# Attention stage: second parts before the statistics, loads between two transpositions, maxima turned amid the value products

## The diff under test

Four moves, all in the first stage; no computation is added or left out. On SyncE the loads due in a unit are issued between its two transpositions and not ahead of the first. On TensorE the wait for `r` and the turning of the maxima stand between the products with `pth` and those with `ptl`, and not ahead of both. On VectorE the subtraction that makes `pl` stands ahead of the statistics of `r`.

```diff
+                loads_till(-1)
                 for u in range(UNITS):
-                    loads_till(u - 1)
                     need(sp, pv_ready, u - 1)
                     sp.wait_ge(ph_done, u + 1)
                     sp.dma_start(pth[u % 2][:, :, :], ph[u % 2][:, :], transpose=True).then_inc(pth_in[u % 2], 16)
+                    loads_till(u - 1)
                     sp.wait_ge(pl_done, u + 1)
                     sp.dma_start(ptl[u % 2][:, :, :], pl[u % 2][:, :], transpose=True).then_inc(ptl_in[u % 2], 16)
...
+                def turn_maxima(u):
+                    t = tile_of(u - 4)
+                    if t is not None:
+                        pe.wait_ge(r_done, t + 1)
+                    if u < UNITS:
+                        pe.wait_ge(max_done, u + 1)
+                        if u == 0:
+                            projected("values", 0, 0)
+                        pe.transpose(MT, mx[u % 2][:, :], c["ident"][:, :]).then_inc(mt_ready, 1)
...
-                    t = tile_of(n - 2)
-                    if t is not None:
-                        pe.wait_ge(r_done, t + 1)
-                    u = n + 2
-                    if u < UNITS:
-                        pe.wait_ge(max_done, u + 1)
-                        if u == 0:
-                            projected("values", 0, 0)
-                        pe.transpose(MT, mx[u % 2][:, :], c["ident"][:, :]).then_inc(mt_ready, 1)
                     if 0 <= n < UNITS:
...
                         for got_in, turned, parts_of in ((pth_in, pth, (0, 1, 2)), (ptl_in, ptl, (0, 1))):
+                            if turned is ptl:
+                                turn_maxima(n + 2)
                             pe.wait_ge(got_in[n % 2], 16 * (n // 2 + 1))
...
                         ins.then_inc(pv_ready, 1)
+                    else:
+                        turn_maxima(n + 2)
...
                         dve.tensor_tensor(r[t % 2][:, :], PROJ, rows_in[(t // 4) % 2][:, t % 4, :], ADD).then_inc(r_done, 1)
+                    u = n + 1
+                    if 0 <= u < UNITS:
+                        dve.wait_ge(ph_done, u + 1)
+                        need(dve, ptl_in[u % 2], 16 * (u // 2))
+                        dve.tensor_tensor(pl[u % 2][:, :], prob[u % 2][:, :], ph[u % 2][:, :], SUB).then_inc(pl_done, 1)
+                    t = tile_of(n - 2)
+                    if t is not None:
                         dve.wait_ge(r_done, t + 1)
                         dve.bn_stats(stats[:, :], r[t % 2][:, :]).then_inc(st_done, 1)
                         dve.wait_ge(st_done, t + 1)
                         dve.nop(nofuse=True)
                         dve.bn_aggr(mv[t % 2][:, :], stats[:, :]).then_inc(mv_done, 1)
-                    u = n + 1
-                    if 0 <= u < UNITS:
-                        dve.wait_ge(ph_done, u + 1)
-                        need(dve, ptl_in[u % 2], 16 * (u // 2))
-                        dve.tensor_tensor(pl[u % 2][:, :], prob[u % 2][:, :], ph[u % 2][:, :], SUB).then_inc(pl_done, 1)
```

## What the kernel has to compute

```python
def _cross_attn(seq, ctx, Wq, Wk, Wv, Wo):      # 16 heads of 16
    Q, K, V = _heads(seq @ Wq), _heads(ctx @ Wk), _heads(ctx @ Wv)
    scores = jnp.einsum('bqhd,bkhd->bhqk', Q, K) * scale
    probs = jax.nn.softmax(scores, axis=-1)
    return jnp.einsum('bhqk,bkhd->bqhd', probs, V).reshape(B, S, D_MODEL) @ Wo

initial, remaining = hidden_states[:, :256], hidden_states[:, 256:]
comp = relu(initial @ W1 + b1) @ W2 + b2        # mean of each 4 rows: 64 keys
remaining_out = _cross_attn(remaining, comp, Wq, Wk, Wv, Wo)
initial_out = _causal_self_attn(initial, Wq, Wk, Wv, Wo)
...
x = _layernorm(x + _L0_attn_ref(x, ...))
```

## The kernel as it stood

| | |
|---|---|
| runs, us | 1738.58, 1738.43, 1741.18 (median 1738.58) |
| the profiled execution | 1743.39 us, span 1741.4 us |
| busy share | PE 88%, PEld 79%, DVE 70%, ACT 53%, POOL 33% |
| mean granted TensorE clock | 0.932 |
| 80 to 180 us (first stage) | PE 94.67, DVE 86.44, ACT 59.38, POOL 58.93 us busy of 100; clock 0.88; DMA 0.82 |
| 180 to 280 us (first stage) | PE 92.51, DVE 85.11, ACT 58.77, POOL 58.16 us busy of 100; clock 0.85; DMA 0.80 |

### Its profile

One profiled execution on the slowest core, in us unless ns is written; L12 is line 12 of the kernel. 1 busy time (PEld: TensorE's weight loads), 2 busy tenths in 40 slices (PEclk: granted clock), 3 DMA queues, 4 the chain that ended last, 5 costly groups with the idle time before them and its releaser, 6 DMA issues. The chain is left out here.

```text
span 1741.4 us, 35810 instructions
## 1 busy us (share of the span) xinstructions
PE 1538.9 (88%) x13586; PEld 1382.0 (79%) x13586; DVE 1218.3 (70%) x2439; ACT 923.2 (53%) x1530; POOL 575.3 (33%) x681
## 2 busy tenths in 40 slices
PE   3899999899881999998599998999989999899995
PEld 2798888887870999998488887888878888788874
DVE  3698797897883888887546657666576665666655
ACT  3565564564642666764355534555345553455533
POOL 0166475564664344444211112111122101211121
PEclk9798796897995899999799999999999999999997
DMA  4687696886963655552222331223412234122340
GB/s 117 120 161 133 142 171 138 144 149 132 168 120 100 217 163 158 169 167 75 64 52 53 61 87 40 64 54 61 87 40 64 54 61 87 40 50 44 61 75 25
DMA packets 376521, 172.79 MB, mean 99 GB/s; under 512 B 321182, under 2 KB 364831, under 8 KB 376224
## 3 DMA queue, kind: packets, MB, share of 16 engines
q1 hardware_dynamic: 366944, 145.24, 40.5%
q0 software_dynamic: 9408, 25.27, 4.5%
HBM read 65.21 MB, written 29.44 MB: 54 GB/s over the span
## 5 line engine op out<-in xcount | busy, mean ns | idle before, releaser
L1742 ACT ACTIVATE c_prob<-c_ps_s,c_nmax 128x128 f32<-128x128 f32 (+7 forms) x64 | 74.5, 1164 | 201.1 <-DVE c_nmax L2011 201.1
L2087 DVE TENSOR_TENSOR c_hl<-c_sq,c_hh 128x512 fp32r<-128x512 f32 x128 | 88.3, 690 | 78.7 <-ACT c_hh L1782 78.7
L1869 PE MATMUL c_ps_o<-c_vh,c_pth 128*128 128x256 f16 x544 | 123.4, 274 | 16.3 <-issue 11.4
L498 ACT ACTIVATE a_prob<-a_ps_s 128x1024 f32<-128x1024 f32 x80 | 82.0, 1025 | 88.5 <-PE a_ps_s L680 88.5
L922 DVE TENSOR_REDUCE a_mx<-a_ps_s 128x16 f32<-128x1024 f32 (+2 forms) x80 | 97.4, 1218 | 41.3 <-PE a_ps_s L622 29.4
L1689 POOL TENSOR_TENSOR c_ve<-c_mv,g_eps 128x1 f32<-128x1 f32 x64 | 27.4, 428 | 296.2 <-DVE c_mv L2081 296.2
L1706 POOL TENSOR_TENSOR c_fve<-c_fmv,g_eps 128x4 f32<-128x4 f32 x16 | 5.1, 317 | 359.7 <-DVE c_fmv L2060 359.7
L1870 PE MATMUL c_ps_o<-c_vl,c_pth 128*128 128x256 f16 x544 | 122.9, 274 | 0.0
L90 PE MATMUL c_ps_s<-c_xh,c_eh 128*128 128x512 f32 (+3 forms) x320 | 120.4, 376 | 2.7 <-DVE c_el L2027 1.5
L2011 DVE TENSOR_REDUCE c_nmax<-c_ps_s 128x1 f32<-128x128 f32 (+7 forms) x64 | 81.8, 1285 | 55.4 <-PE c_ps_s L1859 55.4
L1463 POOL DMA_INDIRECT x<-b_x,b_ids x78 | 78.5, 1006 | 115.4 <-DVE b_x L1426 100.5
(11 more groups left out here) (333 smaller groups left out, 5438.7 us busy)
## 6 DMA issues: line engine op xcount, KB each, us to landing
b_w<-in_mw1b_dram SPq DMA_DIRECT2D x39, 514.0 KB
b_xin<-routed SPq DMA_DIRECT2D x39, 258.0 KB, 3.1
a_raw<-in_xT_dram SPq DMA_DIRECT2D x32, 256.0 KB, 3.4
a_rows<-in_x_dram SPq DMA_DIRECT2D x16, 512.0 KB, 4.5
c_x<-x SPq DMA_DIRECT2D x16, 512.0 KB, 4.2
out_dram<-c_r POOLq DMA_DIRECT2D x16, 512.0 KB, 3.4
raw_w<-in_mw_dram SPq DMA_DIRECT2D x8, 512.0 KB
routed<-t_pad SPq DMA_DIRECT2D x9, 258.0 KB, 2.6
```

What stands on the lines that cost most here:

```text
L1869: pe.matmul(out, pth[u % 2][:, at + t, :], vh[:, t, :], start=t == 0, stop=False)
```

## On the chip

The edit cost 0.69% of the run time.

| | before | after |
|---|---|---|
| median of eight runs, us | 1740.86 | 1751.85 |
| ratio, 95% interval | | 1.0069 [1.0049, 1.0089] |
| the profiled execution, us (span) | 1743.39 (1741.4) | 1748.40 (1746.3) |
| mean granted TensorE clock | 0.932 | 0.931 |
| last subtraction of the first stage starts at | 510.95 us | 516.64 us |

The kernel became 0.69% slower, about 12 us. One execution of the kernel before took 3306.87 us, which the ratio leaves out. The profiled execution of the changed kernel was one of its quicker ones, and that of the kernel before one of its slower ones, so the two traces are only 4.9 us apart; that difference is there already when the first stage ends (516.64 - 510.95 = 5.7 us), and the stages behind it are as before.

What follows compares the result with a forecast made beforehand. The prediction took the gain in the first stage, some 480 of 1741 us with TensorE and VectorE nearly full, as bounded by waits. Gains of 3 + 3 less 2 made 4 us: 1738.6 - 4 = 1734.6 us, range 1727 to 1745 us.

Steps and rivals of the forecast that it cites:

- The loads, counted as zero: SyncE, first stage: loads move from the wide gap before the first transposition to the narrow one before the second; 0 us.
- The early subtraction, counted as 3 us of gain: VectorE, first stage: second parts come 0.63 us earlier; over ten TensorE waits at most 6 us, counted as 3 us.
- the gain is bounded by the waits that end there: First stage: no instruction is removed, only waits can shrink; TensorE's were 10.5 us for second parts, 4.7 for the residual sum.
- The sum, 3 + 3 - 2: First stage: 3 us from earlier second parts, 3 from the residual sum's wait, less 2 for later maxima; 4 us gained.
- The turning amid the products, counted as +3 - 2 us: TensorE, first stage: of 4.7 us waiting for the residual sum 3 us gained; maxima turned 0.61 us later, 2 us lost.
- the shift behind the scaled copy: First stage: shift starts 0.60 us behind the copy, slack used up; 0.05 us lost in some 40 tight units, 2 us.
- The way to the slow side: First stage: loads delay second parts over 0.63 us, maxima come 0.25 us late in 40 units; 1747 us, slower chance 0.28.

## Afterwards

### Why the prediction was wrong

The main cause of the 0.69% is the place of the loads. With the loads put back ahead of the first transposition and all else changed, the kernel took 0.9978 of the time before; with them between the two, 1.0069. They cost 0.91%, some 16 us.

- **The loads, counted as zero: the step that failed.** The prediction said that they move from the wide gap into the narrow one, spare the first parts and stand ahead of the tighter ones, and called that a draw. The direction of both halves was right: TensorE's wait for the first parts went from 4.8 to 0.3 us, that for the second parts from 10.5 to 21.8 us. But there were only 4.8 us to spare and more than twice as much to lose. A load of 256 or 512 KB takes SyncE about 0.6 us to issue, and 34 of the 80 second transpositions went out more than 0.3 us late, 27 us in all. Issuing is the smaller part: with loads of 16-byte pieces in the same place and the real ones ahead of both transpositions the kernel lost 0.34%, with the real ones between 1.33%, both against the kernel with only the subtraction early.
- **The landing behind a load.** In the changed trace the time from issue to landing is known for 40 second transpositions, all of even-numbered units: 3.3 us in the mean with no load straight ahead (7 of them), 4.4 us behind one (24), 6.0 us behind two (8) and 6.3 us behind three (1). The seven are few: of the kernel before the 40 of the odd-numbered units are known, with no load straight ahead, and they took 4.0 us. So the growth of the median from 3.7 to 4.4 us compares different units. The same units with small loads in that place took 3.9 us where one real load had stood and 4.7 us where two had. In the kernel before the first transposition showed the growth already, with its 80 landings: 3.8, 4.3 and 5.4 us behind none, one and two; it has more slack and seldom made TensorE wait. These landings could have been read before the change was timed. The Trainium skill, "DMA: Bandwidth & Descriptors", section "Queues, rings and completion order", says that SyncE and ScalarE each have a ring of their own on every DMA engine and that a ring's descriptors are taken in order. The landings of 4.4 and 6.0 us behind one and two loads agree with it.
- **The early subtraction, counted as 3 us of gain.** The direction was right and the size was off: making the second parts ahead of the statistics, and nothing else, gave 12 us (0.69% of 1737 us), 0.9931 [0.9908, 0.9954]. The term was built from the waits of TensorE alone, on the premise that the gain is bounded by the waits that end there. These fell by 8.4 us, from 10.5 to 4.4 us for the second parts and from 4.8 to 2.5 us for the first. In the trace about half of the shorter stage is less idle time of TensorE, and the other half is less busy time for the same matmuls: 418.0 in place of 430.2 us, at a granted clock of 0.88 in place of 0.86 over the stage, and of 0.93 in place of 0.85 between 180 and 280 us. That the shorter gaps raised the clock is argued and not shown.
- **The sum, 3 + 3 - 2.** It treated the moves as independent. They are not: with the loads between the transpositions the early subtraction is worth nothing that shows (1.0063 with it, 1.0056 without), and 12 us without them. That the issuing and the bytes of the loads fill just the time that the early subtraction frees is the reading that fits.
- **The turning amid the products, counted as +3 - 2 us.** The wait for the residual sum fell from 4.7 to 0.4 us, as predicted. The cost was too small: alone the move made the kernel 0.35% slower, 5 to 6 us, and on top of the early subtraction 0.47%. The prediction priced only the shift behind the scaled copy. Which wait carries the rest is not shown: ScalarE's wait for the turned maxima rose from 15.1 to 48.1 us with this move alone, but its wait for the shifted scores fell from 78.2 to 35.9 us. Once the loads stand between the transpositions this cost is not seen (1.0063 without the move, 1.0069 with it).
- **A number that came out by luck.** The sum of 4 us, with nothing for the loads, is 0.9977 of the time before, and the kernel with the loads put back took 0.9978. Behind it stand a gain four times the one forecast and, for the turning, a loss where a gain of 1 us was counted; they happened to cancel to the forecast.
- **The way to the slow side** that the prediction named had two halves. That the loads delay the second parts happened. That the maxima come too late for the shift, on which its price of 40 x 0.25 = 10 us rested (added to 1738.6 us it makes 1748.6), is not what cost the time: with the turning put back the kernel was as slow (1.0063). The time given, 1747 us, came near by that wrong half; it had only 0.28 of the chances, and the range ended at 1745 us.
- **Who issues.** Moved to ScalarE, the same loads gave 0.9993 [0.9973, 1.0013] of before, with 8.1 us of waits for the second parts and 11.0 us for the first. But 49 of the 50 loads then went out ahead of the first transposition, not between the two, so this says again that their place counts and leaves open what another issuer gives. The Trainium skill, "DMA: Bandwidth & Descriptors", section "Issuing engines are not separate DMA queues", says that DMAs of all issuing engines share the same 16 DMA engines and interleave, and that another issuer only saves the time it takes to initiate them. The waits of the first parts, up from 0.3 to 11.0 us, agree with the sharing; what the other issuer saves no run here shows by itself.

What stays open is how the 0.99% beyond issuing divides between the order within SyncE's queue and the load on the DMA engines at that moment, which a kernel with ScalarE's loads held back until the first transposition is out would show; by which wait the late turning costs its 0.35%; and what made TensorE's busy time shorter with the early subtraction.

### What to carry to other kernels

When bulk loads share a queue with small transfers that someone waits for, put them behind the transfer with the least slack and ahead of the one with the most, and read each one's slack from the waits of its user and its landing with and without a load ahead of it. Time the parts of a combined change by themselves: here one part alone made the kernel 0.69% faster, and the place of the loads took all of it back. A wait taken from the busiest engine by delaying what it hands to another can cost more than it gives: here 4.1 us of wait went, and the kernel became 5 to 6 us slower. And when a test moves an instruction to another engine, read from the trace when it is really issued: ScalarE issued the loads about 1 us before the instruction ahead of them had ended.

### What the runs showed of the hardware

- Issuing a load took SyncE 0.57 to 0.59 us in the median at 16 bytes a piece as at 1 KB a piece (0.4 to 1.7 us in all): with a few hundred pieces, size did not matter. A transposition of 128 x 1024 f16 took at least 1.23 us to issue, so two fill 2.5 of the 6.0 us that a unit took in the mean (80 units, 40.6 to 511.0 us).
- The issue itself can stretch: transpositions took up to 3.4 us to issue in the kernel before, up to 2.9 us in the changed one, and one 4.1 us where ScalarE issued the loads.
- A second transposition with two loads straight ahead of it landed 2.7 us later in the mean than one with none (6.0 against 3.3 us, 8 and 7 of them); a first transposition of the kernel before 1.6 us later (5.4 against 3.8 us, 9 and 40 of them).
- ScalarE issued the loads that follow an activation in its program while that activation was still running: 1.0 us before its end in the median.
